# Two layers of a graph network on one core: the node side of the output is computed inside the second edge layer, and the last stage's copies change engine

### What does this kernel compute?

```python
h = relu(layernorm(x))                                   # node stage
x = x + gcn(h, edge_index=(src, dst), edge_weight)       # edge layer 1: gather h[dst], add into rows src
h = relu(layernorm(x))
# edge layer 2 and the last stage:
filters  = silu(edge_features @ We1 + be1) @ We2 + be2
messages = h[src] * filters
agg = segment_sum(messages, dst)                         # add into rows dst
out = silu(agg @ Wn1 + bn1) @ Wn2 + bn2
x = x + (h + out)
```

### Which lines change?

In edge layer 2, each group now also loads its own node rows (`zr`), takes their statistics together with those of the gathered rows, normalises them on ScalarE (`un`), adds the skip and the output bias on VectorE, and stores the result into `g_table`, which edge layer 1 has finished with. The last stage loads it through sixteen buffers (`uo`) and adds the output matmul straight into it. The bias matmul of the output goes, and so does the GpSimd program of the last stage. VectorE now copies the transposed sums out of PSUM, and ScalarE has the SiLU alone. In the setup, GpSimd also issues 38 indirect transfers to and from scratch tables, whose results nothing uses.

```diff
-AHEAD = {1: 4, 2: 6}
+AHEAD = {1: 4}
+DEEP = 16
...
+            def trial_transfers(pool):
+                nc.gpsimd.iota(trial_at[:, :], [[P, 2 * K]], base=0, channel_multiplier=1).then_inc(trial_set, 1)
+                pool.wait_ge(trial_set, 1)
+                for c in range(4):
+                    put(trial_rows[:, :], P, c, D)
...
+                pool.wait_ge(trial_done, 16 * 18)
+                for c in range(2):
+                    put(trial_rows[:, :], P // 2, c, D, ALU.add)
+                for c in range(2, 4):
+                    put(trial_rows[:, :], P - 1, c, D, ALU.add)
+                for m in range(4):
+                    get(P, m, m, x[:, :], D)
+                pool.wait_ge(trial_done, 16 * 26)
...
+                trial_transfers(pool)
                 for b in range(0, AHEAD[1], 2):
                     nodes_1.coefficients(nc.gpsimd, pool_steps, b, b, b // 2, 2, K, P, "scale")
...  edge layer 2, SyncE
+                            if not isinstance(g, int) or g >= 2:
+                                sp.wait_ge(u_ready, g - 1)
+                                sp.sem_inc(waited, 1)
+                                sp.dma_start(node_rows(g_table, g - 2, K), un[:, b, :, :]).then_inc(u_stored[b], 16)
+                            sp.dma_start(zr[0:n, b, 0:tiles, :], node_rows(z_table[0:N, :], g, tiles)
+                                         ).then_inc(rows_in[b], 16)
...
-                        for b in range(RING):
-                            nodes_2.load(sp, b, 0, b, K, P)
+                        for g in (NG - 1, NG):
+                            sp.wait_ge(u_ready, g + 1)
...
+                        for b in range(2):
+                            sp.wait_ge(u_stored[b], 16 + 16 * len(range(b, NG + 1, 2)))
+                        for slot in range(DEEP):
+                            sp.dma_start(uo[:, slot, :, :], node_rows(g_table, slot, K)).then_inc(u_in[slot], 16)
...  edge layer 2, VectorE
                     def norm(g, i, b, tiles, n):
+                        both = 2 * tiles
+                        dve.wait_ge(rows_in[b], i * 16 + 16)
+                        for j in range(tiles):
+                            nc.vector.bn_stats(st[0:n, tiles + j, :], zr[0:n, b, j, 0:D])
...
-                        layernorm_coefficients(nc.vector, steps, n, tiles, eps_d[0:n, 0:tiles], None, st, small,
+                        layernorm_coefficients(nc.vector, steps, n, both, eps_d[0:n, 0:both], None, st, small,
                                                coef[:, b, 0, :], coef[:, b, 1, :]).then_inc(coef_ready, 1)
+                    def skip_part(g, i, b, tiles, n):
+                        dve.wait_ge(u_normed, g + 1)
+                        here = un[0:n, b, 0:tiles, :]
+                        for j in range(tiles):
+                            last = nc.vector.scalar_tensor_tensor(
+                                out=un[0:n, b, j, :], in0=zr[0:n, b, j, 0:D], scalar=r_now[0:n, b, j:j + 1],
+                                in1=un[0:n, b, j, :], op0=ALU.mult, op1=ALU.add)
+                        steps.link(last)
+                        nc.vector.tensor_tensor(here, here, b2n[0:n, :].unsqueeze(1).to_broadcast([n, tiles, D]),
+                                                ALU.add).then_inc(u_ready, 1)
...
+                            if mlp and k == 1:
+                                skip_part(g, i, b, tiles, n)
...  edge layer 2, ScalarE, behind the ten activations of the gathered rows
+                        act.wait_ge(u_stored[b], i * 16 + 16)
+                        for j in range(tiles):
+                            at = tiles + j
+                            last = nc.scalar.activation(
+                                un[0:n, b, j, :], zr[0:n, b, j, 0:D], ACT.Relu,
+                                scale=coef[0:n, b, 0, at:at + 1], bias=coef[0:n, b, 1, at:at + 1])
+                        last.then_inc(u_normed, 1)
...  last stage, SyncE
+                    sp.dma_start(node_rows(out, g, tiles), uo[0:n, g % DEEP, 0:tiles, :]).then_inc(rows_out[g % DEEP], 16)
+                    before_, to = g - 2, g - 2 + DEEP
+                    if before_ >= 0 and to <= NG:
+                        tiles, n = size(to)
+                        sp.wait_ge(rows_out[to % DEEP], 16 * (before_ // DEEP + 1))
+                        sp.dma_start(uo[0:n, to % DEEP, 0:tiles, :], node_rows(g_table, to, tiles)
+                                     ).then_inc(u_in[to % DEEP], 16)
...  last stage, VectorE
+                def turn(p, i, b, k, js, n):
+                    dve.wait_ge(turned, p + 1)
+                    dve.wait_ge(hid_summed, p + 1)
+                    nc.vector.tensor_copy(mt[:, (b + k) % 2, 0:len(js) * n], mt_p[(b + k) % 2][:, 0:len(js) * n]
+                                          ).then_inc(mt_ready, 1)
...
+                        if to := pair_ahead(g, i, b, k, 2):
+                            turn(*to)
+                        here = uo[0:n, b, js[0]:js[-1] + 1, :]
...  last stage, ScalarE
-                            last = nodes_2.norm(on, nxt[2], js, nxt[4])
...  last stage, TensorE
-                        nc.tensor.matmul(bank_[0:n, 0:len(js) * D], first_rows[:, 0:n], b2n_terms[:, 0:len(js) * D],
-                                         start=True, stop=False, skip_group_check=True)
```

More of the change, by code:

```diff
@@ L44 @@
 assert NG * K == T and NG % 3 == 0 and NG % 2 == 1 and PAIRS > 2
-assert ACT_TILES == K - 2 and RING % 2 == 0 and NG % 2 == 1 and 2 < NG % RING < RING
-assert max(AHEAD.values()) <= RING - 2
+assert RING % 2 == 0 and NG % 2 == 1 and 2 < NG % RING < RING
+assert max(AHEAD.values()) <= RING - 2 and DEEP % RING == 0 and DEEP < NG
 class Steps:
@@ L289, in build @@
             PADS, CONSTS = 3, 9
+            trial_at = ph.enter_context(nc.sbuf_tensor("trial_at", [P, 2 * K], I32))
+            trial_got = ph.enter_context(nc.sbuf_tensor("trial_got", [P, 4, 4 * D], F32))
+            trial_rows = nc.dram_tensor("trial_rows", (2 * K * P, D), F32).ap()
+            trial_short = nc.dram_tensor("trial_short", (4 * P, 2 * Q), F32).ap()
+            trial_long = nc.dram_tensor("trial_long", (4 * P, 4 * D), F32).ap()
+            trial_set, trial_done = (ph.enter_context(nc.semaphore(n)) for n in ("trial_set", "trial_done"))
@@ new lines, in trial_transfers, with at, put, get @@
+            def trial_transfers(pool):
+                def at(n, c):
+                    return bass.IndirectOffsetOnAxis(trial_at[0:n, c:c + 1], axis=0)
+                def put(table, n, c, width, op=None):
+                    how = {"compute_op": op} if op else {}
+                    pool.indirect_dma_start(table, at(n, c), zeros[0:n, 0:width], None, **how).then_inc(trial_done, 16)
+                def get(n, c, m, table, width):
+                    pool.indirect_dma_start(trial_got[0:n, m, 0:width], None, table, at(n, c)).then_inc(trial_done, 16)
+                nc.gpsimd.iota(trial_at[:, :], [[P, 2 * K]], base=0, channel_multiplier=1).then_inc(trial_set, 1)
+                pool.wait_ge(trial_set, 1)
+                for c in range(4):
+                    put(trial_rows[:, :], P, c, D)
+                for c in range(4):
+                    put(trial_short[:, :], P, c, 2 * Q)
+                for c in range(4):
+                    put(trial_long[:, :], P, c, 4 * D)
+                for c in range(4, 7):
+                    put(trial_rows[:, :], P // 2, c, D)
+                for c in range(7, 10):
+                    put(trial_rows[:, :], P - 1, c, D)
+                pool.wait_ge(trial_done, 16 * 18)
[6 more added lines that the diff above has]
+                pool.wait_ge(trial_done, 16 * 26)
+                for m in range(4):
+                    get(P, m, m, x.rearrange("(n k) d -> n (k d)", k=4), 4 * D)
+                pool.wait_ge(trial_done, 16 * 30)
+                for m in range(4):
+                    get(P // 4, m, m, x[:, :], D)
+                pool.wait_ge(trial_done, 16 * 34)
+                for m in range(4):
+                    get(P - 1, m, m, x[:, :], D)
+                pool.wait_ge(trial_done, 16 * 38)
@@ L337, in _ @@
                 pool.wait_ge(weights_in, 16 * 8)
[L338 to L347, removed]
+                pool_steps.link(nc.gpsimd.tensor_copy(rest[:, :], b2e[:, :]))
+                for quadrant in range(3):
+                    pool_steps.link(nc.gpsimd.tensor_copy(b2e_terms[:, 0:D], rest[:, :]))
+                    for at in range(quadrant + 1, 3):
+                        later = slice(at * Q, (at + 1) * Q)
+                        pool_steps.link(nc.gpsimd.tensor_copy(term[later, :], b2e_terms[later, 0:D]))
+                        pool_steps.link(nc.gpsimd.tensor_tensor(rest[later, :], rest[later, :], term[later, :],
+                                                                ALU.subtract))
+                pool_steps.link(nc.gpsimd.tensor_copy(b2e_terms[:, D:2 * D], b2e_terms[:, 0:D]))
+                trial_transfers(pool)
```

(144 more changed lines are left out.)

30 lines of the change are left out of this document (12 added, 18 removed).

### What did one profiled run look like?

One profiled execution on the slowest core, in us unless ns is written; L12 is line 12 of the kernel. 1 busy time (PEld: TensorE's weight loads), 2 busy tenths in 40 slices (PEclk: granted clock), 3 DMA queues, 4 the chain that ended last, 5 costly groups with the idle time before them and its releaser, 6 DMA issues. The chain is left out here.

```text
span 3241.6 us, 36615 instructions
## 1 busy us (share of the span) xinstructions
PE 1292.9 (40%) x5867; PEld 1005.3 (31%) x5867; DVE 1434.2 (44%) x6645; ACT 888.2 (27%) x2208; POOL 2412.7 (74%) x2658
## 2 busy tenths in 40 slices
PE   5300222222222222222144545353645454554899
PEld 3200122222222222222123434242433343333777
DVE  9999412121212121212134444444444343436888
ACT  7677100000000000000012212122222222224999
POOL 2255688888888888888758888888888888865786
PEclk9755555555555555555555655556556555556999
DMA  2199544444444444444334444444444444445885
GB/s 78 34 395 387 165 83 80 83 80 83 80 83 82 82 82 81 83 81 83 39 70 66 72 65 72 66 71 67 71 67 68 69 70 68 68 111 155 275 284 190
DMA packets 270215, 347.69 MB, mean 107 GB/s; under 512 B 41332, under 2 KB 227672, under 8 KB 270168
## 3 DMA queue, kind: packets, MB, share of 16 engines
q0 software_dynamic: 137600, 104.17, 24.6%
q1 hardware_dynamic: 132568, 243.06, 23.5%
HBM read 191.72 MB, written 155.34 MB: 107 GB/s over the span
## 5 line engine op out<-in xcount | busy, mean ns | idle before, releaser
L683 POOL DMA_INDIRECT m_table<-sums,sums_at x391 | 629.7, 1610 | 151.5 <-issue 114.6
L683 POOL DMA_INDIRECT z_table<-sums,sums_at x391 | 633.3, 1620 | 141.2 <-issue 113.4
L833 ACT ACTIVATE sums<-pair_sums 128x256 f32<-128x256 f32 x392 | 149.7, 382 | 2052.9 <-PE pair_sums L899 1976.8
L895 PE MATMUL pair_sums<-got,same 128*128 128x128 f32 x392 | 154.6, 498 | 1151.1 <-DMA got<-g_table,gather_at 890.9
L657 POOL DMA_INDIRECT got<-z_table,gather_at x391 | 405.3, 1037 | 130.4 <-issue 110.6
L657 POOL DMA_INDIRECT got<-g_table,gather_at x391 | 389.0, 995 | 119.1 <-issue 119.1
L895 PEld LDWEIGHTS pair_sums<-got,same 128*128 128x128 f32 x392 | 98.3, 311 | 1207.2 <-issue 1127.0
L702 DVE COPY gather_at<-dst_i 128x10 int32 (+2 forms) x40 | 7.2, 183 | 900.1 <-DMA got<-g_table,gather_at 895.1
L895 PE MATMUL pair_sums<-message,same 128*128 128x128 f32 x392 | 120.3, 406 | 634.2 <-DVE message L758 634.2
L726 DVE SCALAR_TENSOR_TENSOR junk<-spread,key,before 128x128 bf16<-128x128 int32 (+2 forms) x782 | 321.2, 411 | 0.0
L895 PEld LDWEIGHTS pair_sums<-message,same 128*128 128x128 f32 x392 | 95.6, 300 | 642.9 <-issue 599.4
(11 more groups left out here) (155 smaller groups left out, 3367.2 us busy)
## 6 DMA issues: line engine op xcount, KB each, us to landing
z_table<-zt SPq DMA_DIRECT2D x39, 660.0 KB, 8.6
rows_n<-z_table SPq DMA_DIRECT2D x39, 660.0 KB, 8.3
rows_n<-in_x SPq DMA_DIRECT2D x39, 640.0 KB, 6.6
g_table<-gt SPq DMA_DIRECT2D x39, 640.0 KB, 7.2
spread<-in_src_by_tile SPq DMA_DIRECT2D x195, 128.0 KB
m_table<-zeros SPq DMA_DIRECT2D x195, 128.0 KB
spread<-in_dst_by_tile SPq DMA_DIRECT2D x195, 128.0 KB
mn<-m_table SPq DMA_DIRECT2D x39, 640.0 KB, 6.6
```

Source lines behind the costliest of these rows:

```text
L683: pool.indirect_dma_start(sums_table[:, :], bass.IndirectOffsetOnAxis(sums_at[0:n, b, j:j + 1], axis=0), sums[0:n, b, j, :], None, compute ...
L833: nc.scalar.activation(sums[0:n, b, pair[0]:pair[-1] + 1, 0:D], pair_sums[(b + k) % 2][0:n, 0:len(pair) * D].rearrange("p (j d) -> p j d", ...
L895: last = nc.tensor.matmul(bank_[0:n, 0:D], same_[:, 0:n], data[0], start=True, stop=(len(pair) == 1))
```

### How fast was the old version?

| what | us |
|---|---|
| time, median of 3 runs (lowest, highest) | 3232.0 (3231.45, 3232.93) |
| span of the profiled execution | 3241.6 |
| busy: GpSimd (POOL), VectorE (DVE), TensorE (PE), ScalarE (ACT) | 2412.7, 1434.2, 1292.9, 888.2 |
| `m_table` scatter-add issue on POOL, 391 of 1610 ns | 629.7 |
| `z_table` gather issue on POOL, 391 of 1037 ns | 405.3 |
| LayerNorm statistics of one tile on DVE (line 198) | 0.275 each |
| skip multiply-add of one tile on DVE (line 1018) | 0.396 each |
| normalisation of one tile on ACT (line 205, last stage) | 0.507 each |
| addition of the output to one pair on DVE (line 1033) | 0.406 each |
| SiLU (line 1062) and copy of the transposed sums (line 1056) of one pair on ACT | 0.492 and 0.396 each |

### What was predicted before the run?

The prediction took GpSimd's indirect transfers to set the pace until 2960 us, then the last stage. Its terms, -49 + 18 + 7 = -24 us, took 3232 to 3208 us, range 3172 to 3256.

### What happened to the run time?

Slower: a run takes 3.1% more time than it did.

The changed kernel takes 3334.6 us (median of 4 runs, 3325.8 to 3342.6) against 3232.5 us before: the ratio is 1.0308, with a 95% interval of 1.0289 to 1.0328. It is slower by 102 us. The profiled executions differ by 89 us (3330.7 against 3241.6).

What follows compares the result with a forecast made beforehand.

Steps and rivals of the forecast that it cites:

- The last stage: Final stage, after 2960 us: without node rows, LayerNorm and skip term, 1.10 us a pair, 232 us instead of 281, 49 less.
- The layer: Edge layer 2: added VectorE work, about 9 us a group, fits into 13.4 us idle; added traffic costs 18 us.
- The term of 18 us: Edge layer 2: 1.3 MB more traffic per group delays scatters GpSimd waits for, 18 us over 39 groups.
- The 0.45 us: Edge layer 2: assumed cost per group of bursts delaying the scatters GpSimd waits for.
- The way to the other side: Edge layer 2: bursts make every group's scatters land 2 us late, 78 us, giving 3268 us; slower overall had chance 0.23.
- The seam: Before the last stage's first sums: sixteen loads (10.5 MB) queued ahead cost 7 us.
- The trial transfers: Setup: some 38 GpSimd issues, 50 to 70 us, hidden under its wait of 103.6 us, cost nothing.

### Why was the prediction wrong?

**The main cause.** The prediction was 3208 us, 24 us faster; the kernel took 3334.6 us against 3232.5, 102 us slower. The change moved the node side of the output into the second edge layer, and with it 1.3 MB of transfers per group, issued by SyncE as one burst. GpSimd paces that layer by indirect scatters that each wait for the landing of the pair before. The burst makes one pair per group land about 2 us late: its last packet ends 3.5 us behind its issue (median), against 1.4 us before. From the first scatter to the last gather the layer takes 1313.5 us instead of 1212.6, 101 us more; with the load and the store cut to a tenth, and all the added computation kept, it takes 1225.7 us and the kernel 3238.4 us instead of 3334.6. Whether the store or the load does more of it, and whether the packets are held up in the DMA engines or in the memory behind them, no run separates.

**The last stage: right, a fifth too large.** The prediction was 232 us instead of 281, a gain of 49 us. Measured: 238.6 us instead of 277.3 from the first transpose, a gain of 39. It took TensorE's period to be 1.10 us a pair; it is 1.14, with the engine busy 99.95 of 100 us: four pairs of five take the 1.10, the one at the border of a group 1.31. From 3112 to 3200 us it was 1.26 us a pair at a granted clock of 0.96, with one wait of 5.7 us for a copy of transposed sums.

**The layer: the step that failed.** The prediction held that the added VectorE work fits into the 13.4 us that VectorE waited per group, and so costs nothing, and that the bursts cost about 0.45 us a group, 18 us in all. The first half is true as far as data go: in groups 8 to 37 no scatter's sums were ready less than 11.6 us ahead of it. It was not free all the same, since with the load and the store cut to a tenth the added work still cost 13 us, 12 of them in longer GpSimd issues. The term of 18 us, the whole price of the move in this layer, was mis-sized nearly sixfold: a group took 35.5 us instead of 32.7, 2.8 us more, and the layer 101 us. The 0.45 us had no row behind it, where the trace had a number for the room. At the end of the old kernel, where nothing stands between two pairs of scatters, GpSimd is idle 2.6 us for each landing, and in the regular part two gathers and their gaps cover 2.9 us. That is a margin of 0.3 us, and a "wait of 0.3 us, nothing else" in the view of waits looks the same with a margin of 0.3 us as with one of 3. The way to the other side that the prediction named, every group's scatters 2 us late and 78 us in the layer, is what happened: the waits ahead of scatters grew by some 80 us (from 8 to 90) and the issues by some 20. "Slower" had been given a chance of 0.23.

The Trainium skill, "DMA: Bandwidth & Descriptors", section "Queues, rings and completion order", says that each DMA engine takes whole packets in turn from the queues that have work. A scatter's packets would then take turns with those of the burst; the late last packets (3.5 us against 1.4), and the 56 us that came back when the same bytes went in five pieces, agree.

**Traffic and compute are not additive.** From first scatter to last gather, compute alone (load and store cut to a tenth) costs 13 us, nearly all in longer issues. Traffic alone (all the added VectorE and ScalarE work left out) costs 41 us, all in waits ahead of the scatters. Both cost 101 us: about 20 in issues and 82 in waits. So of the 47 us that belong to neither alone, some 37 are waits. The packets show that the landings themselves get later: behind the burst the last packet of a pair ended 3.55 us after its issue on average with the compute and 3.01 without, and the pair after that was late in 12 of 29 groups with it and in 1 without. The burst's own packets ran 5.9 us from first to last with it and 5.3 without (medians). Leaving out ScalarE's part alone made the kernel 16 us faster, VectorE's part alone 49 us, of which about 28 are shorter issues. By what path the added computation makes packets later stays open. The extra transfers of instructions (last section) can't be most of it: without VectorE's part they were gone, and the waits were still 78 us of 90.

**The seam: size and place wrong.** The prediction had 7 us for sixteen loads ahead of the first sums. From the last scatter to the first transpose nothing was lost (11.4 against 11.2 us), but the same loads ran against the last scatters, three of which waited 7 us each instead of 2.6: 14.2 us.

**The trial transfers: wrong.** The prediction counted 50 to 70 us of issues under a wait of 103.6 us, so nothing. It took the issue times from the edge layers (1.0 and 1.6 us), where VectorE runs 32-bit passes. In the setup VectorE runs 16-bit passes nearly without a break, most issues took about 2.36 us, all 38 took 90.6 us, and with their waits they ran to 143 us. The first gather of edge layer 1 came 20.5 us late; without the transfers the kernel took 3306.8 us, 28 us less.

In sums: predicted -49 + 18 + 7 + 0 = -24; in the traces -38.7 + 100.9 + 14.2 + 0.2 + 20.5, and -8.0 in edge layer 1 and the start of layer 2, which is +89.1.

### What carries over to other kernels?

An engine that shows no wait on a chain of transfers may be within a fraction of a microsecond of one. Before traffic is added beside it, look for a place in the trace where the same transfer is waited for with nothing in between, take its landing time there, and subtract what covers it in the regular part; here that was 2.6 us under 2.9. If the trace keeps single packets, the last packet of a transfer dates its landing even where the profile names no one for the wait. Where large transfers must run beside such a chain, cut them into pieces: the same bytes in five pieces, not even evenly spread, gave back 56 of 102 us. And take the length of a GpSimd issue from a stretch with the same VectorE work beside it: 1.0 us beside one kind of pass was 2.36 us beside another.

### What did the runs show of the hardware?

- A gather took 0.98 to 1.2 us to issue beside VectorE's 32-bit edge-layer passes and a scatter-add 1.6 us. Beside its 16-bit one-hot passes eleven indirect DMAs in a row (the fifth to the fifteenth) took 2.35 or 2.36 us, each ending within 0.25 us of the start of the one small copy per round; the first three had taken 0.99 to 1.20 us.
- A 32-bit tensor_tensor of 128x1280 with both inputs in SBUF (1.49 us) lengthened indirect issues that it overlapped: of 66 that it touched 26 took over 0.4 us longer than usual, 1.24 us at most. Without VectorE's added work, this pass among it, no issue was that long.
- The last of the 256 packets of a pair of scatter-adds ended 1.4 us (median) behind the pair's issue, and 3.5 us behind it beside a burst of 1.3 MB in 5 KB packets. The waiting GpSimd started again 1.4 us after that packet.
- With the VectorE program of edge layer 2 made longer, the queue of instruction transfers carried 124 packets instead of 37, and VectorE stood still 6.4 us (mean) once per turn of its loop (two groups), each time beside a burst (2302.9 to 2309.4 us, burst 2302.6 to 2308.4); with the traffic cut, the stop was 3.6 us. It lay within VectorE's spare time here, since VectorE still waited 208 us for gathered rows from 1800 to 2900 us. Without the added VectorE work the count is 37 again. From the page, section 3, first the changed kernel, then the one without compute:

```profile
q14 instruction: 124, 1.01, 0.1%
```

```profile
q14 instruction: 37, 0.30, 0.0%
```
